# Image 0's late inverse columns by matmul, its last quarter scaled by GpSimd, and the weights' roundings in other places

**Profiler page.** The page is one execution under the profiler, slowest core; times in us unless marked ns, Lnnn a source line. Parts: engine busy times, 40 slices in busy tenths (PEclk is TensorE's granted clock), DMA queues, the critical chain, the costliest instruction groups (busy, mean ns, idle before and its releaser), DMA issues.

```text
span 307.8 us, 3627 instructions; the slowest of 8 cores (305.6 to 307.8 us)
## 1 busy us (share of the span) xinstructions
PE 294.1 (96%) x1328; PEld 189.1 (61%) x1328; DVE 221.9 (72%) x294; ACT 172.7 (56%) x241; POOL 170.6 (55%) x91
## 2 busy tenths in 40 slices
PE   7997999999999999999999999999899999999990
PEld 7743344444647865444444647888688788888870
DVE  0499999946979898764879658996996699522252
ACT  1448877785867401464535465626899966444410
POOL 1275776999890822899853330468364819990000
PEclk9999999999999999999999999999999999999997
DMA  6922869680040559222000404700000000051018
GB/s 148 301 105 53 191 186 227 172 259 10 2 136 0 155 109 245 73 37 51 17 2 6 131 3 130 277 2 2 0 0 0 2 0 1 2 204 69 0 49 225
DMA packets 27154, 27.58 MB, mean 90 GB/s; under 512 B 18432, under 2 KB 19584, under 8 KB 26752
## 3 DMA queue, kind: packets, MB, share of 16 engines
q1 hardware_dynamic: 26864, 27.09, 32.0%
q10 hardware_dynamic: 272, 0.26, 0.4%
HBM read 18.96 MB, written 4.19 MB: 75 GB/s over the span
## 4 chain that ended last, share of the span: by engine, by line
PE 81%; DVE 9%; ACT 2%; DMA 2%; POOL 2%; issue 1%; DVEq 1%; POOLq 0%
PE ring L110 20%; PE ring L112 20%; PE ring L111 20%; PE qv_bank L110 3%; PE qv_bank L112 3%; PE qv_bank L111 3%; PE ring L1397 2%; PE ring L1529 2%; DMA tokens<-in_x 2%; PE ring L1445 1%; DVE early L1022 1%; PE qv_bank L1397 1%; PE norm_bank L110 1%; PE norm_bank L112 1%; PE norm_bank L111 1%
## 5 line engine op out<-in xcount | busy, mean ns | idle before, releaser
L1162 DVE TENSOR_TENSOR h_lo<-ring,h_hi 128x512 fp32r<-128x512 f32 x32 | 21.9, 687 | 27.4 <-PE qv_bank L112 18.3
L814 ACT ACTIVATE ring<-ring,fc1b 128x512 f32<-128x512 f32 x32 | 21.1, 658 | 29.5 <-PE ring L112 29.5
L1085 DVE SCALAR_TENSOR_TENSOR w<-fc_staged,interp_taps,w 128x512 f32<-128x512 f32 x24 | 28.5, 1188 | 0.6
L110 PE MATMUL ring<-gq,xt_hi 128*128 128x512 f16 x64 | 24.3, 379 | 1.6 <-DMA xt_lo<-xn_lo 1.6
L110 PE MATMUL ring<-ek_hi,mt 128*128 128x512 f32 x64 | 25.5, 398 | 0.0
L112 PE MATMUL ring<-ek_hi,mt 128*128 128x512 f32 x64 | 25.0, 390 | 0.0
L111 PE MATMUL ring<-ek_lo,mt 128*128 128x512 f32 x64 | 24.9, 390 | 0.0
L500 POOL TENSOR_TENSOR ek_lo<-e_tmp,ek_hi 128x1024 fp32r<-128x1024 f32 x6 | 14.1, 2355 | 19.6 <-ACT ek_hi L650 19.6
L111 PE MATMUL ring<-ll_lo,w_hi 128*128 128x512 f32 x64 | 24.9, 389 | 0.0
L110 PE MATMUL ring<-ll_hi,w_hi 128*128 128x512 f32 x64 | 24.9, 389 | 0.0
L112 PE MATMUL ring<-ll_hi,w_lo 128*128 128x512 f32 x64 | 24.9, 389 | 0.0
(11 more groups left out here) (239 smaller groups left out, 816.2 us busy)
## 6 DMA issues: line engine op xcount, KB each, us to landing
fc_staged<-in_fc_rows SPq DMA_DIRECT2D x8, 1024.0 KB, 6.8
out_dram<-tokens SPq DMA_DIRECT2D x8, 512.0 KB, 3.6
tokens<-in_x SPq DMA_DIRECT2D x1, 2048.0 KB, 10.3
w<-in_fc_t SPq DMA_DIRECT2D x1, 2048.0 KB, 9.5
staged<-in_wqkv_t SPq DMA_DIRECT2D x2, 512.0 KB, 8.3
tokens<-in_x SPq DMA_DIRECT2D x1, 1024.0 KB, 12.2
staged<-in_wqkv_t SPq DMA_DIRECT2D x1, 1024.0 KB, 13.4
staged_v<-in_wqkv_t SPq DMA_DIRECT2D x1, 1024.0 KB, 7.2
```

Of the source, the lines that this page charges most:

```text
L110: nc.tensor.matmul(out, a_hi, b_hi, start=start, stop=False, skip_group_check=skip)
L814: nc.scalar.activation(hbank[i % RING], hbank[i % RING], ACT.Gelu, bias=fc1b[:, g:g + 1]).then_inc(h_act.sem, 1)
L1085: stt(to, fc1_st[:, u % 2, i, :], coef[:, m, i:i + 1], to, ALU.mult, ALU.add).then_inc(tap, 1)
L1162: tt(h_lo[:, i % RING, :], hbank[i % RING], h_hi[:, i % RING, :].bitcast(F32), ALU.subtract).then_inc(h_lo_r.sem, 1)
```

**Starting point.**

| what | value |
|---|---|
| time, median of 2 runs | 310.68 us (310.51 to 310.84) |
| profiled execution | 309.59 us, span 307.8 us, the slowest core |
| spans of the eight cores | 305.6 to 307.8 us, granted clock 0.992 to 0.996 |
| TensorE matmul busy | 294.1 us, 96% of the span |
| VectorE | 221.9 us, 72% |
| ScalarE | 172.7 us, 56% |
| GpSimd | 170.6 us, 55% |
| chain that ended last | TensorE 81%, VectorE 9%, ScalarE 2%, DMA 2%, GpSimd 2% |

**Task.**

```python
x = x + _L0_conv_ref(_ln_c(x), L0_conv_w_qkv, L0_conv_w_proj, L0_conv_b_proj)
t = _to_tokens(x)
t = t + _L0_ffn_ref(_ln_t(t), L0_ffn_fc1_w, L0_ffn_fc1_b, L0_ffn_fc2_w, L0_ffn_fc2_b)

# _ln_c:  (v - mean over channels) / sqrt(var over channels + 1e-6)
# _L0_conv_ref:
qkv = jnp.einsum('dc,bcn->bdn', w_qkv, x_flat)
k = jax.nn.softmax(k, axis=-1)
q = jax.nn.softmax(q, axis=-2)
qv = jnp.einsum('bhct,bhdt->bhcd', q, v)
out = jnp.einsum('bhcd,bhdn->bhcn', qv, k)
out = jnp.einsum('dc,bcn->bdn', w_proj, out) + b_proj[None, :, None]
# _L0_ffn_ref: Haar transform, fc1 + exact gelu + fc2 on the low band, inverse transform
```

**Modification.** Image 0's second and third parts: ScalarE copies the scaled inverse row to SBUF, two one-column matmuls for each part turn it into columns in the norm's bank, and ScalarE copies those out; VectorE's pick and sum stay for the first part alone. GpSimd, no longer VectorE, scales the last quarter of x. On ScalarE the roundings of Wq's two halves go behind the row copy of the third part and behind the last rounding of x, and Wk's row maximum goes behind both. On GpSimd both remainders of Wq, and those of Wk, come ahead of image 1's channel sums. On TensorE Wk's spread stands between the third and fourth gram chunk, gram chunks 3 to 5 are elsewhere, and image 1's first mean follows the first k tile.

```diff
@@ -329,6 +329,7 @@
         added0 = [sem(f"x0_added{h}") for h in range(FIRST)]
         xs0, xhi0, xlo0 = sem("x0_scaled"), sem("xn0_hi_ready"), sem("xn0_lo_ready")
         on_diagonal, inv_col_r = sem("inverse_on_diagonal"), sem("inverse_columns")
+        inv_row_r, inv_turned = sem("inverse_rows"), sem("inverse_turned")
         xt_in = [sem(f"xt_in{i}") for i in range(XT_DEPTH)]
         xs1, xhi1, xlo1 = sem("x1_scaled"), sem("xn1_hi_ready"), sem("xn1_lo_ready")
         k_full = cnt("k_full", PAIRS)
@@ -522,6 +523,14 @@
                 add(xn_lo[:, rows(c), :, :], chunks(squares0[min(c, 2)][:, :, within(c)]), xn_hi[:, rows(c), :, :],
                     ALU.subtract).then_inc(xlo0, 1)
 
+            def last_scale():
+
+                pool.wait_ge(inv_row_r, 2)
+                pool.wait_ge(n0.sq_added, 4)
+                pool.wait_ge(xs0, 3)
+                add(squares0[2][:, :, within(3)], xc[:, :, quarter(3)],
+                    r0[:, within(3)].unsqueeze(1).broadcast_to((P, J, FT)), ALU.mult).then_inc(xs0, 1)
+
             def weight_low(part, ks=range(2)):
                 col = slice(COLUMN[part], COLUMN[part] + C)
                 for k in ks:
@@ -578,14 +587,14 @@
             first_low(0)
             first_square_sum(2)
             first_low(1)
-            weight_low(Q_PART, (0,))
+            last_scale()
             first_low(2)
-            weight_low(Q_PART, (1,))
             first_low(3)
+            weight_low(Q_PART)
+            weight_low(K_PART)
             pool.wait_ge(x1_in, 16)
             channel_pair(n1, xb[:, 1, :, :], 0)
             channel_sum(n1, 0)
-            weight_low(K_PART)
             channel_pair(n1, xb[:, 1, :, :], 1)
             channel_sum(n1, 1)
             weight_low(V_PART)
@@ -692,6 +701,15 @@
                 act.wait_ge(xs0, c + 1)
                 copy(xn_hi[:, rows(c), :, :], chunks(squares0[min(c, 2)][:, :, within(c)])).then_inc(xhi0, 1)
 
+            def inverse_row(q):
+                act.wait_ge(n0.inv_dev, q + 1)
+                copy(first_guess_row(q)[0], var0[q], scale=-0.5 * X_SCALE).then_inc(inv_row_r, 1)
+
+            def inverse_column(q):
+
+                act.wait_ge(inv_turned, q)
+                copy(inv_col[:, rows(q)], nbank[:, 0:2], scale=C / (P * X_SCALE)).then_inc(inv_col_r, 1)
+
             def first_guess(q):
                 if q == 2:
                     act.wait_ge(inv_col_r, 2)
@@ -829,23 +847,27 @@
             first_guess(1)
             first_square(2)
             q_high(0, 1)
-            weight_high(Q_PART, (0,))
+            inverse_row(1)
+            inverse_column(1)
+            q_exps(0, 2)
             first_high(1)
-            q_exps(0, 2)
             first_guess(2)
             q_exps(0, 3)
             q_high(0, 2)
+            inverse_row(2)
+            weight_high(Q_PART, (0,))
+            first_high(2)
+            inverse_column(2)
+            q_high(0, 3)
+            q_exps(0, 4)
+            first_high(3)
+            weight_high(Q_PART, (1,))
             weight_bound(K_PART)
-            first_high(2)
-            weight_high(Q_PART, (1,))
-            q_high(0, 3)
-            first_high(3)
-            q_exps(0, 4)
-            weight_bound(V_PART)
             q_high(0, 4)
             q_exps(0, 5)
+            weight_bound(V_PART)
+            q_high(0, 5)
             weight_high(K_PART, (0,))
-            q_high(0, 5)
             q_exps(0, 6)
             weight_high(K_PART, (1,))
             q_high(0, 6)
@@ -853,9 +875,9 @@
             q_high(0, 7)
             weight_high(V_PART)
             act.wait_ge(w_lo_r[K_PART], 2)
-            square(n1, xc, sq_c1, 0)
             k_tile(0, 0)
             k_high(0, 0)
+            square(n1, xc, sq_c1, 0)
             gram_high(0)
             square(n1, xc, sq_c1, 1)
             for u in range(2):
@@ -1004,14 +1026,17 @@
                 dve.wait_ge(norm.guess_err, h + 1)
                 stt(bank, bank, 3.0, r, ALU.subtract, ALU.mult).then_inc(norm.inv_dev, 1)
 
-            def first_inverse(q):
+            def first_inverse():
+                newton(n0, var0[0], 0, LN_C_EPS, first_guess_row(0))
+                dve.wait_ge(n0.inv_dev, 1)
+                picked = first_guess_row(0)[1].rearrange("p (k n) -> p k n", k=2)
+                stt(picked, var0[0].rearrange("p (k n) -> p k n", k=2), -0.5,
+                    ident[:, :].unsqueeze(1).broadcast_to((P, 2, P)), ALU.mult, ALU.mult).then_inc(on_diagonal, 1)
+                dve.wait_ge(on_diagonal, 1)
+                nc.vector.reduce_sum(inv_col[:, rows(0)], picked, AX.X).then_inc(inv_col_r, 1)
+
+            def late_newton(q):
                 newton(n0, var0[q], q, LN_C_EPS, first_guess_row(q))
-                dve.wait_ge(n0.inv_dev, q + 1)
-                picked = first_guess_row(q)[1][:, 0:FT].rearrange("p (k n) -> p k n", k=2)
-                stt(picked, var0[q][:, 0:FT].rearrange("p (k n) -> p k n", k=2), -0.5,
-                    ident[:, :].unsqueeze(1).broadcast_to((P, 2, P)), ALU.mult, ALU.mult).then_inc(on_diagonal, 1)
-                dve.wait_ge(on_diagonal, q + 1)
-                nc.vector.reduce_sum(inv_col[:, rows(q)], picked, AX.X).then_inc(inv_col_r, 1)
 
             def first_scale(c):
 
@@ -1019,6 +1044,7 @@
                 dve.wait_ge(n0.inv_dev, q + 1)
                 if q:
                     dve.wait_ge(n0.sq_added, 2 * q)
+                    dve.wait_ge(inv_row_r, q)
                 stt(squares0[q][:, :, within(c)], xc[:, :, quarter(c)], -0.5 * X_SCALE,
                     var0[q][:, within(c)].unsqueeze(1).broadcast_to((P, J, FT)), ALU.mult, ALU.mult).then_inc(xs0, 1)
 
@@ -1182,7 +1208,7 @@
             query_max()
             weight_diagonal(Q_PART)
             weight_scale(Q_PART)
-            first_inverse(0)
+            first_inverse()
             q_shift_chunk(0, 0)
             first_centre(1)
             first_scale(0)
@@ -1191,21 +1217,20 @@
             q_low(0, 0)
             first_centre(2)
             q_normal(0, 1)
-            first_inverse(1)
+            late_newton(1)
+            q_shift_chunk(0, 2)
             first_scale(1)
-            q_shift_chunk(0, 2)
             q_low(0, 1)
             q_shift_chunk(0, 3)
             q_normal(0, 2)
-            first_inverse(2)
+            late_newton(2)
+            q_low(0, 2)
             first_scale(2)
-            q_low(0, 2)
             q_normal(0, 3)
-            weight_diagonal(K_PART)
-            first_scale(3)
             q_shift_chunk(0, 4)
             q_low(0, 3)
             q_normal(0, 4)
+            weight_diagonal(K_PART)
             for t in range(5, CHUNKS):
                 if t == 6:
                     weight_diagonal(V_PART)
@@ -1216,9 +1241,10 @@
                 q_normal(0, t)
             weight_scale(V_PART)
             q_low(0, CHUNKS - 1)
+            k_tile(0, 0)
             wait(dve, q_full, 0, RAW)
+            dve.wait_ge(xs0, 4)
             centre(n1, xb[:, 1, :, :], xc, nbank[:, :], 0)
-            k_tile(0, 0)
             gram_low(0)
             centre(n1, xb[:, 1, :, :], xc, nbank[:, :], 1)
             k_tile(0, 1)
@@ -1460,12 +1486,26 @@
                 else:
                     pe.wait_ge(n0.sq_added, 2 * q)
                     pe.wait_ge(n0.centred, q + 1)
+                    if q == 2:
+                        pe.wait_ge(inv_col_r, 2)
                     nc.tensor.matmul(var0[q], ones32, total0[:, 1, PART[q]], start=True, stop=True).then_inc(n0.var, 1)
+
+            def turn_inverse(q):
+
+                pe.wait_ge(inv_row_r, q)
+                if q == 1:
+                    pe.wait_ge(n0.centred, FIRST)
+                else:
+                    pe.wait_ge(xs0, 3)
+                for k in range(2):
+                    row = first_guess_row(q)[0][:, k * P:k * P + P]
+                    last = nc.tensor.matmul(nbank[:, k:k + 1], row, ones32[:, 0:1], start=True, stop=True)
+                last.then_inc(inv_turned, 1)
 
             def weight_spread(part):
                 pe.wait_ge(w_diag, part + 1)
                 if part == K_PART:
-                    pe.wait_ge(xs0, 4)
+                    pe.wait_ge(inv_col_r, FIRST)
                 if part == V_PART:
                     pe.wait_ge(w_bits, 3)
                 nc.tensor.matmul(spread_max[part], ones32, diag[:, :], start=True, stop=True).then_inc(w_spread, 1)
@@ -1487,24 +1527,27 @@
             first_mean(2)
             first_variance(1)
             raw_query(3, range(J))
+            turn_inverse(1)
             first_gram_chunk()
             raw_query(4, range(J))
             gram_chunk(0, 1)
+            turn_inverse(2)
             raw_query(5, range(J))
+            gram_chunk(0, 2)
             weight_spread(K_PART)
-            gram_chunk(0, 2)
+            gram_chunk(0, 3)
 
             for b in range(B):
                 for t in range(1 if b else RAW, CHUNKS):
                     chunk(b, t)
```

(10 more changed lines are left out.)

**Estimate beforehand.** TensorE, nearly gapless between 30 and 100 us, was taken as the limit; GpSimd's late sums delay its variance about 4.6 us, swallowing the wait at Wk's spread, and k remainders can add a half: 310.7 + 4.8 = 315.5 us, range 311.0 to 317.8.

**Effect.** The edit cost 2.1% of the run time.

The kernel became slower: 317.25 us median against 310.61 us, a ratio of 1.0213 (95% interval 1.0188 to 1.0237), or 6.6 us.

A forecast was written before the change was run, and what follows sets the result against it.

The forecast's parts named there:

- GpSimd's order: On GpSimd, Wk's remainders wait for its second rounding ahead of image 1's sums; TensorE's variance comes about 4.6 us later.
- the two pieces of that sum: GpSimd's list: Wk's second rounding ends near 58.9 us, then 2.1 us of remainder and 23.0 us of the rest: 84.0.
- The wait at Wk's spread: TensorE reaches Wk's spread at about 46.6 us, the spread starts near 48.9 us: a new wait of 2.3 us.
- The wait ahead of the first gram chunk: On TensorE, the 1.58 us wait that hangs on image 0's first quarter stays.
- the half microsecond that the prediction allowed for: GpSimd's k remainders, behind the late list ahead of TensorE's variance, can add a half to the 4.6 us.
- That nothing later gives it back: Behind image 1's variance nothing recovers the delay, so 310.7 + 4.8 = 315.5 us.
- The way out that the prediction named: ScalarE, relieved of Wq, rounds Wk early enough that GpSimd's sums meet TensorE's variance: 309.5 us; no separate chance given.
- the likeliest outcome: Whole kernel: a time within 2% of the kernel before, chance 0.75; slower by over 2% had 0.23.

**Why the prediction was right, and where its steps missed.**

**The main cause was foreseen: GpSimd's order.** The change put Wk's remainders (what the rounding of Wk leaves over) ahead of image 1's channel sums. GpSimd then idled 4.97 + 1.02 us for Wk's roundings while the sums' tokens had landed at about 51.8 us, started the sums at 62.80 us, and delivered the first square sum 2.67 us too late to TensorE's matmul for image 1's first variance. With only that order put back the changed kernel stood at 1.0043 of the kernel before instead of 1.0213, and the kernel before with that order, and with image 1's first mean, centring and squares moved to suit it, went to 1.0103. The prediction put the variance at 84.0 us, 4.6 us later than before; it came at 83.9 us, once the 2.74 us are taken off by which the slowest core reached Wq's spread matmul later than the slowest core of the kernel before. (That is an early matmul from which each core is counted here; the median core is that of the eight, in one execution.) So close a hit is partly luck, as the two pieces of that sum were off in opposite directions: Wk's second rounding ended about 1 us earlier than estimated (60.65 - 2.74 = 57.9 us, not 58.9), and GpSimd took 26.0 us from there instead of 25.1, as its square sums slowed (1.71 and 1.59 us where the kernel before had 1.27).

**The wait at Wk's spread was right in kind and too long.** With Wk's row maximum late on ScalarE, TensorE was to wait 2.3 us for the matmul that spreads it; 1.48 us were measured. On the same time scale TensorE arrived as forecast (46.45 against 46.6 us) and the row maximum ended as forecast (47.4 against 47.7 us), but the diagonal took VectorE 0.28 us, not about a microsecond. The prediction was right not to add this wait to the larger one: the variance came 4.5 us later on the median core, close to the 4.6 us forecast for GpSimd alone. But it isn't free: with Wk's row maximum alone moved forward the variance wait stayed at 2.7 us, yet the variance came 0.8 us earlier, and the ratio was 1.0169 (1.0133 to 1.0205).

**The wait ahead of the first gram chunk didn't stay as such.** The prediction kept the 1.58 us for the first transposed tokens; the trace shows a 1.30 us wait for ScalarE's copy of the inverse row in its place. The sum didn't depend on it.

**The term left out is the clock.** The prediction took 4.8 us in all, as if TensorE came out of a wait at the speed at which it went in. After the 2.67 us wait seven of eight cores fell to 1.2 GHz. From the variance to the output matmuls the slowest core took 8.8 us and the median core 7.4 us, where the kernel before took 5.75 us. So on the median core, counted from Wq's spread matmul, the 6.2 us are 4.5 us at the variance, about as forecast, and 1.7 us behind it, for which the sum had next to nothing. The 1.7 us aren't the clock's price alone. With the wait filled by matmuls on a constant tile the clock stayed up on every core, but TensorE then waited 0.6 us at the last k tile for ScalarE's exponent, which hung on GpSimd's k remainders (the half microsecond that the prediction allowed for). So filled, the median core ended 1.0 us earlier than with the change as it is, and the ratio was 1.0170 (1.0138 to 1.0201), an interval that overlaps that of the change. What lies between the 6.2 us and the 6.6 us of the slowest core no run separates: the cores of one execution reach Wq's spread up to 4 us apart, and the slowest decides.

**That nothing later gives it back** held: on the median core, counted from Wq's spread, image 1's second variance came 6.2 us later (80.8 instead of 74.6 us), and so did the end.

**The way out that the prediction named**, a ScalarE freed early enough for GpSimd still to meet the variance, didn't happen: Wk's last rounding came 1.5 us later than before (57.9 against 56.4 us), not earlier. The predicted 315.5 us lay 1.75 us below the 317.25 us measured, inside the range. Whether the likeliest outcome, a time within 2%, came isn't settled: the ratio is 1.0213, and its interval, 1.0188 to 1.0237, holds 1.02.

**What stays open:** with GpSimd's order put back and Wk's row maximum moved forward 0.28% is left, 0.8 us by the median core. The two groups of column matmuls take 0.61 + 0.50 us, which is of that size, but they weren't tried alone, and at image 1's second variance the median core was only 0.25 us behind the kernel before (74.86 against 74.61 us after Wq's spread). Where the rest comes from isn't shown.

**What to carry to other kernels.**

Before moving an operation ahead in one engine's list, ask what it waits for and what stood in that wait: here 6.2 us of ready sums had covered the wait for a rounding, and every later delivery of that engine moved. An engine at 55% busy can set the end if its list has an unbroken run up to a deadline of the busiest engine; add that run up from its last release. A new idle gap of TensorE costs its length and perhaps a stretch at half clock behind it, so read the granted clock just after the gap as well as the gap.

**What the runs showed of the hardware.**

TensorE's granted clock was 1.00 before each of these gaps, and what followed differed from core to core; each count is of one execution. After gaps of 1.48 us (the changed kernel, at Wk's spread) no core fell below 1.00 in the stretch of 40 to 75 us. After 1.9 us, in the kernel before with GpSimd's new order, five of eight did. After 2.67 us seven of eight did in the changed kernel, and four of eight where Wk's row maximum was moved forward besides, so the length of the gap alone doesn't settle it. With twelve small matmuls on a constant tile in the 2.67 us gap, 2.9 us of them, all eight stayed at 1.00.

A slowed stretch isn't lost in full: in the changed kernel the slowest core took 3.0 us longer from the variance to the output matmuls than core 3 did, which kept its clock, but then met no wait at the last k tile, where core 3 waited 0.6 us.
